# A Mamba layer with a mixture of experts: TensorE's job table beside the scan rearranged, the sequence loop written out

**Profile.** The page is one execution under the profiler, slowest core; times in us unless marked ns, Lnnn a source line. Parts: engine busy times, 40 slices in busy tenths (PEclk is TensorE's granted clock), DMA queues, the critical chain, the costliest instruction groups (busy, mean ns, idle before and its releaser), DMA issues. The chain is left out here.

```text
span 3147.9 us, 36738 instructions
## 1 busy us (share of the span) xinstructions
PE 2455.8 (78%) x9730; PEld 1466.8 (47%) x9731; DVE 2030.3 (64%) x2482; ACT 1737.1 (55%) x2717; POOL 2071.8 (66%) x888
## 2 busy tenths in 40 slices
PE   6679778887986987888798789757658999999600
PEld 2445444554554545455455445544424565566300
DVE  2789988788888888889788887987401111111255
ACT  4877777786777678678677767753101112211111
POOL 0988997897888789779878978994351111111154
PEclk9789889988998998999899899867879999999855
DMA  3544545455454545545454554452692222222265
GB/s 114 165 149 165 169 165 165 148 171 181 157 164 164 157 155 174 166 156 171 155 167 160 163 177 145 161 174 74 199 141 69 63 67 67 63 63 67 87 197 177
DMA packets 201583, 447.81 MB, mean 142 GB/s; under 512 B 34272, under 2 KB 34400, under 8 KB 200104
## 3 DMA queue, kind: packets, MB, share of 16 engines
q1 hardware_dynamic: 168848, 374.23, 38.1%
q0 software_dynamic: 12960, 35.73, 4.1%
q10 hardware_dynamic: 19584, 35.66, 3.1%
HBM read 400.80 MB, written 44.73 MB: 142 GB/s over the span
## 5 line engine op out<-in xcount | busy, mean ns | idle before, releaser
L956 DVE TENSOR_TENSOR_SCAN v<-ps,v 128x512 f32<-128x512 f32 x1024 | 1199.3, 1209 | 154.8 <-ACT ps L660 136.9
L460 POOL TENSOR_TENSOR v<-du,b_bc 128x2048 f32<-128x2048 f32 x256 | 1161.1, 4539 | 168.4 <-PE ps L841 165.6
L660 ACT ACTIVATE ps<-delta,a_neg 128x512 f32<-128x512 f32 x1024 | 691.9, 687 | 363.8 <-DVE v L956 353.7
L841 PE MATMUL ps<-ident,v 128*128 128x128 f32 x4096 | 575.1, 291 | 116.2 <-POOL v L468 101.7
L794 PE MATMUL ps<-xn_t,w_in 128*128 128x512 f32 x1024 | 532.7, 670 | 165.0 <-DVE u L916 104.2
L841 PEld LDWEIGHTS ps<-ident,v 128*128 128x128 f32 x4096 | 512.6, 151 | 271.9 <-issue 142.6
L964 DVE TENSOR_TENSOR v<-v,ps 128x1024 f32<-128x1024 f32 x352 | 421.9, 1199 | 26.5 <-ACT ps L668 26.4
L468 POOL TENSOR_TENSOR v<-v,c_bc 128x1024 f32<-128x1024 f32 x160 | 377.4, 2359 | 80.7 <-DVE v L956 80.4
L794 PEld LDWEIGHTS ps<-xn_t,w_in 128*128 128x128 f32 x1024 | 209.6, 215 | 415.0 <-issue 320.0
L1332 PE MATMUL moe_ps<-w,xt 128*128 (+1 forms) x1280 | 398.7, 465 | 1.8 <-ACT xt L1416 1.5
L1235 POOL DMA_INDIRECT xg<-x_dram,got x72 | 68.6, 953 | 497.4 <-PE moe_ps L1323 459.8
(11 more groups left out here) (164 smaller groups left out, 2496.5 us busy)
## 6 DMA issues: line engine op xcount, KB each, us to landing
b_bc<-bc_rows_dram SPq DMA_DIRECT2D x256, 512.0 KB, 4.4
c_bc<-bc_rows_dram SPq DMA_DIRECT2D x512, 256.0 KB, 3.6
w_in<-w_in_dram SPq DMA_DIRECT2D x128, 256.0 KB, 3.0
y_rows_dram<-y ACTq DMA_DIRECT2D x72, 256.0 KB, 2.0
w<-w_dram SPq DMA_DIRECT2D x9, 1408.0 KB, 18.2
out_dram<-y ACTq DMA_DIRECT2D x40, 256.0 KB, 2.3
w_f<-w_f_dram SPq DMA_DIRECT2D x36, 256.0 KB, 4.1
x_in<-x_dram SPq DMA_DIRECT2D x8, 1024.0 KB, 6.7
```

Source lines behind the costliest of these rows:

```text
L460: pool.tensor_tensor(v[:, k % RING_V], du[:, GW * g:GW * (g + 1)].unsqueeze(2).to_broadcast(each), b_bc[:, k % RING_BC].unsqueeze(1).to_br ...
L660: act.activation(da_ps[s % RING_DA][:], delta[:, blk], ACT.Exp, scale=a_neg[:, blk, state:state + 1]).then_inc(da_made, 1)
L841: return pe.matmul(y_ps[tt // 2][:, (tt % 2 * GW + j) * P:(tt % 2 * GW + j + 1) * P], src[:, tt * P:(tt + 1) * P], ident[:], is_transpose= ...
L956: dve.tensor_tensor_scan(h, da_ps[s % RING_DA][:], h, 0.0, ALU.mult, ALU.add).then_inc(scanned, 1)
```

**Starting point.**

| | us |
|---|---|
| median of three | 3140.72 (3138.34 to 3146.89) |
| the profiled execution | 3149.62 |
| its span in the trace | 3147.9 |
| PE busy in the span | 2455.8 (78%) |
| PE weight load busy (PEld) | 1466.8 (47%) |
| DVE busy | 2030.3 (64%) |
| ACT busy | 1737.1 (55%) |
| POOL busy | 2071.8 (66%) |

**Reference program.**

```python
xz = rmsnorm(x, w_norm) @ W_in                      # 512 -> 2048
xs, res = split(xz, 2)
xs = silu(causal_conv(xs, conv_w) + conv_b)         # 4 taps
dt_r, B, C = split(xs @ W_xp)                       # 128, 16, 16
delta = softplus(dt_r @ W_dt + b_dt)
h[t] = h[t-1] * exp(delta[t] * A) + delta[t] * B[t] * xs[t]     # 1024 x 16 states
y[t] = sum over states (h[t] * C[t]) + xs[t] * D
x1 = layernorm(x + (y * silu(res)) @ W_out + x)
combine = top2(sigmoid(x1 @ gate_w.T)), normed to 2.5
routed = sum over experts of combine * ((silu(x1 @ w1) * (x1 @ w3)) @ w2)
shared = (silu(x1 @ sw1) * (x1 @ sw3)) @ sw2
out = layernorm(x1 + routed + shared)
```

**Patch.**

`JOBS_AT` holds a tuple of jobs for each half step, where it had one job or none. The jobs `h` go from steps 20, 24 and 27 to 14, 15 and 16, `out` 0 to 3 from steps 23 to 25 to 18, 19, 20 and 23, `v` from 30 and 31 to 24, 26 and 29, `down` 0 and 1 from step 0 of the next sequence to 30 and 31, the `x1t` from steps 14, 15, 16 and 18 to 12 and 13, and `out` 4 to 7 one step ahead; small jobs (`fin`, `xt`, `x1t`, `delta`) lie two in one half step. Stages of `delta` group 2 and 1 of ScalarE and GpSimd move one step later; the layer norm of ACT takes two tiles a step, at 9 and 10; the silu of `h` moves from step 28 to step 20, where the second silu of `u` is, and with it one reload of ScalarE's table falls away. Loads and stores of the shared expert come earlier. Every engine's loop over sequences 2 to 6 is written out, so that its registers become constants.

```diff
--- before.py
+++ after.py
@@ -35,38 +35,38 @@
 
 
 JOBS_AT = {
-    0: (("down", 0, -2), ("down", 1, -2)),
-    1: (("down", 2, -2), ("fin", 6, -1)),
-    2: (("fin", 7, -1), ("delta", 4, 0)),
-    3: (("out", 4, -1), ("delta", 5, 0)),
-    4: (("out", 5, -1), ("down", 3, -2)),
-    5: (("out", 6, -1), None),
-    6: (("out", 7, -1), ("res", 4, 0)),
-    7: (("res", 5, 0), None),
-    8: (("res", 6, 0), ("delta", 6, 0)),
-    9: (("res", 7, 0), ("delta", 7, 0)),
-    10: (("xt", 0, 1), ("fin", 0, 0)),
-    11: (("xt", 1, 1), ("xt", 2, 1)),
-    12: (("xt", 3, 1), ("u", 0, 1)),
-    13: (("u", 1, 1), ("fin", 1, 0)),
-    14: (("u", 2, 1), ("x1t", 0, -1)),
-    15: (("u", 3, 1), ("x1t", 1, -1)),
-    16: (("u", 4, 1), ("x1t", 2, -1)),
-    17: (("u", 5, 1), ("fin", 2, 0)),
-    18: (("u", 6, 1), ("x1t", 3, -1)),
-    19: (("u", 7, 1), ("fin", 3, 0)),
-    20: (("h", 0, -1), ("dt_begin", 0, 1)),
-    21: (("bc_begin", 0, 1), ("dt", 0, 1)),
-    22: (("bc", 0, 1), ("delta", 0, 1)),
-    23: (("delta", 1, 1), ("out", 0, 0)),
-    24: (("out", 1, 0), ("h", 1, -1)),
-    25: (("out", 2, 0), ("out", 3, 0)),
-    26: (("res", 0, 1), ("fin", 4, 0)),
-    27: (("res", 1, 1), ("h", 2, -1)),
-    28: (("res", 2, 1), ("delta", 2, 1)),
-    29: (("res", 3, 1), ("delta", 3, 1)),
-    30: (("fin", 5, 0), ("v", 0, -1)),
-    31: (("v", 1, -1), ("v", 2, -1)),
+    0: ((("down", 2, -2),), ()),
+    1: ((("fin", 6, -1), ("fin", 7, -1)), (("down", 3, -2),)),
+    2: ((("out", 4, -1),), ()),
+    3: ((("out", 5, -1),), ()),
+    4: ((("out", 6, -1), ("delta", 4, 0)), (("delta", 5, 0),)),
+    5: ((("out", 7, -1),), ()),
+    6: ((("res", 4, 0),), ()),
+    7: ((("res", 5, 0),), ()),
+    8: ((("res", 6, 0),), ()),
+    9: ((("res", 7, 0),), (("delta", 6, 0),)),
+    10: ((("xt", 0, 1),), (("xt", 1, 1), ("delta", 7, 0))),
+    11: ((("xt", 2, 1), ("fin", 0, 0)), (("xt", 3, 1), ("fin", 1, 0))),
+    12: ((("x1t", 0, -1), ("x1t", 1, -1)), (("u", 0, 1),)),
+    13: ((("u", 1, 1),), (("x1t", 2, -1), ("x1t", 3, -1))),
+    14: ((("u", 2, 1),), (("h", 0, -1),)),
+    15: ((("u", 3, 1),), (("h", 1, -1),)),
+    16: ((("u", 4, 1),), (("h", 2, -1),)),
+    17: ((("u", 5, 1),), (("fin", 2, 0), ("fin", 3, 0))),
+    18: ((("u", 6, 1),), (("out", 0, 0),)),
+    19: ((("u", 7, 1),), (("out", 1, 0),)),
+    20: ((("out", 2, 0),), (("dt_begin", 0, 1),)),
+    21: ((("bc_begin", 0, 1),), (("dt", 0, 1),)),
+    22: ((("bc", 0, 1),), (("delta", 0, 1),)),
+    23: ((("delta", 1, 1),), (("out", 3, 0),)),
+    24: ((("res", 0, 1),), (("v", 0, -1),)),
+    25: ((("res", 1, 1),), ()),
+    26: ((("v", 1, -1),), (("fin", 4, 0), ("fin", 5, 0))),
+    27: ((("res", 2, 1),), ()),
+    28: ((("res", 3, 1),), (("delta", 2, 1),)),
+    29: ((("v", 2, -1),), (("delta", 3, 1),)),
+    30: ((), (("down", 0, -1),)),
+    31: ((("down", 1, -1),), ()),
 }
 SHARED = ("x1t", "h", "v", "down")
 PER_SEQ = {"xt": TT, "u": BLK, "dt": 1, "bc": 1, "delta": BLK, "res": BLK, "fin": BLK, "out": BLK,
@@ -79,18 +79,18 @@
 SKIP_AT = {3: (1, 0), 13: (2, 0), 17: (3, 0), 26: (0, 1)}
 
 
-EXP_AT = {4: (2, 0), 11: (3, 0), 24: (0, 1), 30: (1, 1)}
-LN_AT = {5: (2, 0), 12: (3, 0), 25: (0, 1), 31: (1, 1)}
-LACK_AT = {6: (2, 0), 13: (3, 0), 26: (0, 1), 0: (1, 0)}
-CLAMP_AT = {7: (2, 0), 14: (3, 0), 27: (0, 1), 1: (1, 0)}
-DELTA_AT = {8: (2, 0), 15: (3, 0), 28: (0, 1), 2: (1, 0)}
-DU_AT = {9: (2, 0), 16: (3, 0), 29: (0, 1), 3: (1, 0)}
+EXP_AT = {5: (2, 0), 11: (3, 0), 24: (0, 1), 30: (1, 1)}
+LN_AT = {6: (2, 0), 12: (3, 0), 25: (0, 1), 31: (1, 1)}
+LACK_AT = {7: (2, 0), 13: (3, 0), 26: (0, 1), 1: (1, 0)}
+CLAMP_AT = {8: (2, 0), 14: (3, 0), 27: (0, 1), 2: (1, 0)}
+DELTA_AT = {9: (2, 0), 15: (3, 0), 28: (0, 1), 3: (1, 0)}
+DU_AT = {10: (2, 0), 16: (3, 0), 29: (0, 1), 4: (1, 0)}
 MEANS_AT, LN_ROOT_AT = 7, 8
-LAYERNORM_AT = {10: 0, 11: 1, 12: 2, 13: 3}
-SILU_H_AT = 28
-LOAD_F_AT = {14: (0, 1), 22: (2,), 26: (3,), 29: (4,), 31: (5,)}
-STORE_LOGITS_AT = 30
-STORE_X1_AT, LOAD_RE_AT, STORE_BC_AT = 15, 20, 24
+LAYERNORM_AT = {9: (0, 1), 10: (2, 3)}
+SILU_H_AT = 20
+LOAD_F_AT = {12: (0, 1), 16: (2,), 18: (3,), 20: (4,), 26: (5,)}
+STORE_LOGITS_AT = 19
+STORE_X1_AT, LOAD_RE_AT, STORE_BC_AT = 12, 16, 24
 
 NTOK = NB * L
 NT = NTOK // P
@@ -114,11 +114,9 @@
 
 def jobs_at(step, half, past, last):
 
-    own = ("res", step, 0) if not past and step < GB and half == 0 else None
-    job = JOBS_AT[step][half]
-    if job and (job[2] < -past or last and (job[2] > 0 or job[2] == -1 and job[0] in SHARED)):
-        job = None
-    return [x for x in (own, job) if x]
+    own = [("res", step, 0)] if not past and step < GB and half == 0 else []
+    return own + [job for job in JOBS_AT[step][half]
+                  if job[2] >= -past and not (last and (job[2] > 0 or job[2] == -1 and job[0] in SHARED))]
 
 
 def stage_at(table, step, last):
@@ -129,7 +127,7 @@
     return job[0].endswith("_begin")
 
 
-EVERY_JOB = [job for s in sorted(JOBS_AT) for job in JOBS_AT[s] if job]
+EVERY_JOB = [job for s in sorted(JOBS_AT) for half in JOBS_AT[s] for job in half]
 PROLOGUE = [(k, i, 1) for k, i, d in EVERY_JOB if d > 0 and k != "res"]
 EPILOGUE = [(k, i, -1) for k, i, d in EVERY_JOB if d < 0 and k not in SHARED]
 
@@ -259,13 +257,9 @@
         dram = {"w_xp": w_xp, "w_dt": w_dt, "w_out": w_out, "w_down": w_down, "w_norm": w_norm,
                 "conv_w": conv_w, "conv_b": conv_b, "b_dt": b_dt, "skip": skip, "a_neg": a_neg}
 
-        def sequences(eng, body):
-
-            body(0, 0, False)
-            body(1, 1, False)
-            with eng.Fori(2, NB - 1) as b:
-                body(b, 2, False)
-            body(NB - 1, 2, True)
+        def sequences(body):
+            for b in range(NB):
+                body(b, min(b, 2), b == NB - 1)
 
         @block.sync
         def _(sp):
@@ -396,7 +390,7 @@
                     if k == STORE_BC_AT and not last:
                         store_bc(b + 1)
 
-            sequences(sp, body)
+            sequences(body)
             store_x1(NB - 1)
             sp.wait_ge(x1_stored, 16 * NB)
             sp.wait_ge(logits_stored, 16 * (NB - 2))
@@ -495,7 +489,7 @@
                     if k == X_ROOT_AT and not last:
                         x_root(b + 1)
 
-            sequences(pool, body)
+            sequences(body)
             ln_root(NB - 1)
 
         @block.scalar
@@ -756,10 +750,10 @@
                     if (k in SILU_U_AT and not last or k in SILU_RES_AT and not (first and k == 0) or first and k == GB + 1
                             or k == SILU_H_AT and past and not last):
                         act.preload_act_table_set(EXP_LN)
-                    if k in LAYERNORM_AT and not first:
-                        layernorm(b - 1, LAYERNORM_AT[k])
-
-            sequences(act, body)
+                    for i in LAYERNORM_AT.get(k, ()) if not first else ():
+                        layernorm(b - 1, i)
+
+            sequences(body)
             take_y(NB - 1, GROUPS - 1)
             for i in range(TT):
                 layernorm(NB - 1, i)
@@ -889,7 +883,7 @@
                         fill(b, kind, i, d)
                 rebase()
 
-            sequences(pe, body)
+            sequences(body)
             sum_states(NB - 1, STEPS - 2, 1, False)
             sum_states(NB - 1, STEPS - 1, 0, False)
             sum_states(NB - 1, STEPS - 1, 1, False)
@@ -987,7 +981,7 @@
                     scan(b, k, 3)
                     consume(b, jobs_at(k, 0, past, last))
 
-            sequences(dve, body)
+            sequences(body)
             weigh(NB - 1, STEPS - 1, 1)
             consume(NB, EPILOGUE, EPILOGUE_BANKS)
             dve.wait_ge(stats_made, TT * NB)
```

**Effect.** New time over old: 0.9952, so close to no change.

| | us |
|---|---|
| median after | 3126.99 (3123.5 to 3129.33) |
| median before | 3140.72 (3138.34 to 3146.89) |
| ratio | 0.9952, 95% interval 0.9938 to 0.9967 |
| the profiled execution after, and its span | 3128.35, 3126.5 |

Both medians are of five executions. The kernel is 14 us faster, where 72 us were forecast; the time lies near the upper end of the range of 3025 to 3135 us.

What follows compares the result with a forecast made beforehand. Different engines bound each stretch: DVE and TensorE, TensorE, then POOL. Savings of 10 and 3.6 us, less 1.6 us for bank waits, gave 12 us a sequence, 72 us over six: 3069 us, range 3025 to 3135 us.

Steps and rivals of the forecast that it cites:

- The loop was given nothing: Loop over sequences 2 to 6: writing it out adds no work, so it was given no gain.
- The steps that end a sequence: Eight steps from 1355.8: TensorE loses four groups, 14.4 us; POOL then sets the pace at 61 us, 10 less.
- The steps that make `u`, 14 to 19: TensorE gains five groups, loses transposes and slow clock: 51 us beside DVE's 50.69, so nothing is gained.
- The TensorE-bound steps: Five steps with TensorE busy all 42.50 us: they lose one group, 3.6 us.
- POOL's stretch and the one after stay: Eight steps with POOL busy 59.50 of 60.20 us, and the stretch after: both keep their times.
- The strongest way to the other side: u groups wait behind h or out at banks; eight steps grow 2.5 us, 15 us a sequence, 3230 us; slower 0.14.

**Why the prediction was wrong.**

The forecast was 3069 us, from 12 us a sequence over six sequences, all of it from TensorE's job table; the kernel took 3127.0 us.

**The main cause.** The measured gain of 14 us is that of the written-out loop, and the job table gave nothing on balance. With the loop written out alone the kernel took 3119.2 us (ratio 0.9918), with the table alone, in a loop, 3144.0 us (1.0007), and with both 3127.0 us (0.9952). So the loop was worth 22 us without the table and 17 us with it, and the table cost 8 us where the loop was gone. That the kernel became faster at all, and that its time lies inside the range, is luck: it is owed to the part of the change that was given nothing, and with the table alone the time lies outside the range.

**The loop was given nothing, and that term was wrong.** The prediction said that writing the loop out adds no work and left it at zero. It takes away stops. In the trace before, ScalarE stood still at each of the four turns with nothing shown that it waited for, 7.0 us in all, VectorE at three of them, 7.3 us, and TensorE soon after each, 5.5 us; with the loop written out there is no such wait. With the table in a loop VectorE stood still for 3.7 us at one turn, while the instruction queues moved eight packets in 12 us; with the loop written out they moved none there. Sequences 2 to 5, each followed by a turn, needed 9.2 to 9.4 us for their last step, and sequence 6, in the same loop but with no turn behind it, 6.8 us. The register work of the loop stays in sequence 6, and that sequence took 263.8 us where the others took 268.8 to 269.7, so it is the turn that costs. All of this was in the trace before, as time that an engine spent on "issue" at one and the same place of each sequence. The Trainium skill, page "Runtime: NRT & Kernel Launch", section "Instruction fetch mechanics", says that a taken branch breaks the sequential prefetch, and that a target outside the pages at hand has to be fetched before execution goes on; this case's traces agree, with the packets at the turn and stops of 1.7 to 3.8 us on ScalarE and VectorE. Only part of the gain falls at the turn itself: of 5.0 us a sequence, 2.3 are in the stretch from step 25 to step 0. Another 1.2 are in steps 20 to 24, where the first matmul group, behind the same wait of 2.3 us, takes 3.70 us in three of the four sequences and no longer 5.39, and why its clock is higher was not found; how the rest comes about was not taken apart.

**The steps that end a sequence: right way, too small.** The prediction took four groups of matmuls out of the stretch from step 25 to step 0 and expected 10 us. It fell from 70.8 to 54.2 us, of which the loop has 2.3 us (68.5 with the loop written out alone) and the table 14.3. By the tables it is five groups that leave (`out` 3, `h` 2, `v` 0 and two `res`; of the matmuls of these kinds 74 stood there and 34 stand there now), while the eight transposes of `fin` 6 and 7 come in. The estimate let GpSimd set the pace at its old busy time of 54.8 us plus some, 61 us; it has only 50.8 us of work between the same marks now, and VectorE with 53.1 of 54.2 us is nearest to setting the pace. TensorE's 44.9 us fit beside it.

**The steps that make `u`, 14 to 19: a load was not in the sum.** The prediction added up 51 us for TensorE beside 50.7 us for VectorE, and said that nothing changes. TensorE came to 53.7 us, VectorE to 49.8, and the stretch grew from 56.7 to 62.3 us. Of the 2.7 us that TensorE is above the sum, 2.2 are the group of `h` 2: behind its wait it takes 5.77 us, not 3.60. `h` 2 now runs in step 16, its weights are loaded in step 16, right behind a reload of 1 MB, and DMA engines that are 93.8% busy bring them after 9.3 us. TensorE waits 8.0 us and VectorE 7.7. With that load a step earlier, the kernel took 3103.1 us; with the reload a step later instead, 3107.5 us. So this one line of the load table cost 24 us. The remaining 2.5 us of growth was not taken apart; VectorE waits 2.4 us for the `u` behind ScalarE's silu burst where it waited 1.7 before, and it has additions for `out` of 0.7 us in this stretch that it had not.

**The TensorE-bound steps: the group that was to leave them did not.** The prediction read "busy 42.5 of 42.5 us" as TensorE setting the pace in steps 20 to 24, rightly, and took off one group of 3.6 us. It miscounted. `h` 0, `h` 1 and `out` 0 and 1 leave, but `out` 3, `v` 0 and two `res` come in, and in every one of sequences 1 to 6 TensorE has 154 matmul instructions between the two marks in both kernels (154 and 156 in the windows shown, whose edges are rounded to 0.1 us). Its busy time fell with the stretch, from 42.5 to 40.7 us in the sequence shown, and the whole 1.8 us is the first group: before it stood behind a wait and took 5.39 us, and now `out` 2 stands there without a wait and takes 3.60. So this step of the sum should have been zero groups, and what came instead is a clock effect that was not in it.

**"POOL's stretch and the one after stay": this step failed.** They grew from 60.2 to 66.2 and from 38.7 to 42.5 us. GpSimd had been busy 59.5 of 60.2 us, and it was taken for granted that TensorE's order would not matter there. But GpSimd can write the next `v` only when TensorE's sums have read an old one, and the table puts `fin` 6 and `fin` 7 into one half step, with `down` 3 behind them: two jobs fill both of the PSUM banks that jobs share, the third waits 2.6 us for VectorE, the sum behind it comes late, and GpSimd stands still for 4.1 us. In step 4 `delta` 5 waits 3.6 us in the same way. With the jobs of steps 1 to 6 and the delta stages back in their old places, and the early load, the ratio to the kernel before went from 0.9872 to 0.9754, and the first of the two stretches from 66.8 to 62.4 us, with GpSimd busy for 62.0 of 62.3 us in it. Most of the growth of the second is only that the third `u` group, the mark at its end, now stands behind the `x1t` jobs and the wait ahead of them: counted by VectorE's scans, steps 8 to 14 took 61.5 us with the loop written out alone and 62.8 with the whole change.

**The sum.** Against the kernel with its loop written out (263.8 us a sequence), the table took 14.3 and 0.5 us away and added 6.0, 6.1 and 4.8 us, which leaves some 2.2 us a sequence too much. The strongest way to the other side that was named, a chain of `u` behind `h` and `out` at the banks, did not come: steps 15 and 16 take 9.3 us each in both kernels, and steps 18 and 19 grew by 0.7 us each, not by 2.5.

**What to carry to other kernels.**

When jobs are moved, move the loads that feed them by the same number of steps, and look at what is issued just ahead of each: here a single load in the step that needed it cost 24 us of a kernel of 3127 us. Count what leaves and what enters each stretch from the tables: here a group was taken off a stretch in which TensorE's count of instructions stayed at 154. A job that is put beside another takes a buffer from the third; in an in-order engine everything behind the third then waits, also the work of an engine that looked saturated. Idle time put down to "issue", at the same point of every turn of a loop, is a sign that the turn costs something; here writing the loop out gave 4 to 5.5 us a turn.

**What the runs showed of the hardware.**

- At a loop turn ScalarE stood still for 1.7 to 1.8 us and VectorE for up to 3.8 us; writing the loop out was worth 17 to 22 us over four turns.
- The same group of eight matmuls behind the same wait of 2.3 us took 5.39 us in one kernel and 3.70 us in another, with a granted clock of 0.96 and 1.00 in the stretch that it opens.
- A load of 256 KB landed after 9.3 us just behind one of 1 MB in the same queue, after 6.8 us without it, and after 4.1 us in the median of the kernel before.
